# Second layer's dense stage of a two-layer attention and mixture-of-experts kernel: block 1 mixed behind block 0, and the engines' orders redone

## Chip, cores and metric

The kernel runs on one core of a Trainium2 chip. The metric is device time in microseconds (us) of one execution; several executions of the same kernel are timed, and their median is compared.

## What is computed

The input x is 16 sequences of 128 tokens with 128 features, in 32-bit floats, so 2048 tokens. Two layers follow one another, each with a conditioning step and a mixture of experts, and each adds its result to x:

```
x = x + FFN0(Attention0(x, side, lengths))     # 24 experts, the best 2 of each token, gelu, 512 hidden units
x = x + FFN1(Pool1(x, types))                  # 8 experts, the best 2, SwiGLU, 176 hidden units, and 2 shared experts

# Pool1
scores = tanh(x @ W1 + b1) @ v                                  # one number per token, 32 hidden units
mask   = l <= j, l >= j or l != j, by the sequence's type       # one 128 x 128 mask per sequence
p      = softmax(where(mask, scores along l, -1e30))
pooled = (p @ x) / count(mask)

# FFN1 of the pooled tokens t
s       = softmax(t @ gate_w.T);  w, i = top2(s);  w = 2.5 * w / sum(w)
experts = sum over the two of  w * (silu(t @ wg[i]) * (t @ wu[i])) @ wd[i]
shared  = (silu(t @ sg) * (t @ su)) @ sd                        # 352 hidden units
```

## The kernel before

One function holds a block of code for each engine: TensorE (PE), VectorE (DVE), ScalarE (ACT), GpSimd (POOL) and SyncE (SP). Each block is a list of calls in the order in which the engine works through them, and the engines meet at semaphores. Nothing reorders the calls at run time: an engine whose next call waits does nothing else meanwhile.

**First layer.** Attention goes over the 16 sequences. A gate then gives each token two of 24 experts, and POOL writes each token's row, by a scatter with indices, into its experts' regions in DRAM. The expert loop works on tiles of 128 rows: 24 base tiles, one for each expert, and then extra tiles for the experts that hold more than 128 rows, in rounds of four (RING = 4). PE multiplies up (L861) and down (L866), DVE adds the bias to each result tile (L1554), and POOL sends it back by scatters (send_results, L674) to the two rows that each token owns in the DRAM table ys. Each scatter that has landed adds 16 to one of the four semaphores y_out, the one of the tile's place in its round.

The planner is the DVE function read_table (from L1564). It runs while the base tiles do: DVE counts the tokens of each expert, a small multiplication on PE puts the extra tiles in a list, and read_table makes the words by which SP, PE and POOL find each round's tiles. Its last instructions make two numbers in `rounds`: the number of rounds of extra tiles, and the value that each y_out must have before block 0's results may be loaded. After block 0's four sequences DVE keeps each expert's count of tokens (cnt4); the bound is that of the base tiles alone if no count is over 128, and that of all rounds otherwise (L1576 to L1582). PE waits for plan_ready ahead of its tile's result at L866.

SP loads the weights and rows of the tiles: load_w1 (L498), the rows of base tiles at L516 and of extra tiles at L534. Between the two it reads `rounds` into registers (value_load, L523 and L524), and at each round three packed words.

**Second layer.** The 16 sequences are four blocks of four, k = 0 to 3. SP loads a block's result rows (load_y12, L495) into one of two buffers y12 and its input rows (load_xr, L492) into one of two buffers xr; POOL adds a residual to these (add_residual, L671). What SP waits for at that point of its order is this:

```
for r in ring:
    sp.wait_ge(y_out[r], whole)
load_y12(0)
for r in ring:
    sp.wait_ge(y_out[r], 16 * (E0 // RING) + 16 * nr)
load_y12(1)
for k in range(2, NB):
    sp.wait_ge(x2_ready, k - 1)
    load_xr(k)
    load_y12(k)
```

A block then passes through the engines in this chain, called the dense stage below:

- mixing (DVE, L1659 and L1664): the token's new value x2 from its two results, their gates and the residual.
- turn_x2 (PE, L927), keep_x2T (ACT, L1191), hidden (PE, L932), tanhs (ACT, L1197), scores_along (PE, L936): the scores of the pooling, along the free axis. 
- bend (DVE, L1673): the masks' bias is added and the maximum found. exps (ACT, L1204), weigh (DVE, L1681 to L1683): the weights.
- turn_weights (PE, L941), keep_pnT (ACT, L1211), pooled_turned (PE, L947), keep_plT (ACT, L1215), pooled_rows (PE, L954), keep_rows (ACT, L1220): the pooled tokens, turned and as rows.
- logits (PE, L960), choose (DVE, L1690 to L1704), ranks (PE, L967 to L971), find_places (DVE, L1709 to L1716), route_exps (ACT, L1227), route_gates (DVE, L1721 to L1728): the two experts of each token, its place in the expert's region, and its gates.
- send_rows (POOL, L701): eight scatters a block, which carry the pooled rows and gates to the experts' regions.
- shared(k, 0) to shared(k, 2) (PE, L981 and L982; silus on ACT, L1234; DVE, L1737), shared_down (PE, L990) and shared_sum (DVE, L1742): the shared experts, in three slices, added to x2.

In the trace x2 and the turned tiles appear as w_all, the pooled rows as rows_all, and the PSUM banks as bank. The chains of even and odd blocks use one PSUM bank each (ps_chain), so a block waits there for the block two before it; the tiles th, pn, pnT, ms and pickb exist once, so each block waits for the one before it as well. When all 32 scatters have landed and plan1 (DVE) has laid out the second layer's tiles, SP loads them (L559, L560) and the loop over the expert tiles begins, with PE turning a tile at L1056.

The order of the calls is written out by hand for PE (from L995), ACT (from L1236) and DVE (from L1764).

## Time and profile before

| | us |
|---|---|
| Median of 3 runs | 467.24 |
| Lowest and highest run | 465.13 and 468.09 |
| Profiled execution | 467.82 |
| Its span, first to last instruction | 465.9 |
| PE busy in the span | 381.9 (82%) |
| DVE busy | 267.9 (58%) |
| ACT busy | 245.6 (53%) |
| POOL busy | 197.9 (42%) |

The profile comes from one execution, and the durations below are its own. Times in a row of the timeline are counted from the span's start. The mark at the end of a row says how long the engine was idle ahead of the instruction and what ended that time; "remote" and "issue" stand where the trace names no instruction that did.

### The profile page before, as it was taken

To read this page: it belongs to the slowest core of one execution; us is meant where nothing else is said; L and a number is where in the kernel's file an instruction comes from. 1 tells how busy PE (TensorE), PEld (TensorE's weight loads), DVE (VectorE), ACT (ScalarE), POOL (GpSimd) and SP (SyncE) were. 2 spreads that over 40 slices of the span, in tenths; PEclk is the share of its full clock that TensorE was granted. 3 is DMA by queue.
4 is the path that set the end of the run, shared out by engine and by line. 5 is a ranking of instruction groups with operands and counts; after the bars stand their busy time and mean duration, and the time that the engine had idled before them with its cause. 6 is when DMAs were issued, how large, how long until landed. Compare 5 with 4: busy or idle time off the path is not lost.

```text
span 465.9 us, 10241 instructions
## 1 busy us (share of the span) xinstructions
PE 381.9 (82%) x2635; PEld 272.8 (59%) x2636; DVE 267.9 (58%) x1074; ACT 245.6 (53%) x742; POOL 197.9 (42%) x270
## 2 busy tenths in 40 slices
PE   3699999999999954999988874969786699888830
PEld 3356666665656524899988771544454466666620
DVE  4766788878887882766623244763536244444414
ACT  1388788878888823456545433655622133333310
POOL 3531245344533445355445551166065125555540
PEclk9999999999999975999999995888898879999985
DMA  7202998887677042677666623211010112222218
GB/s 170 45 26 63 393 290 208 203 205 176 151 198 155 14 122 86 169 193 207 162 182 159 185 86 114 67 46 35 13 46 33 49 35 79 66 68 68 57 24 256
DMA packets 61071, 57.13 MB, mean 123 GB/s; under 512 B 6042, under 2 KB 49703, under 8 KB 60768
## 3 DMA queue, kind: packets, MB, share of 16 engines
q1 hardware_dynamic: 56288, 48.10, 39.8%
q0 software_dynamic: 4736, 8.47, 5.3%
q8 instruction: 21, 0.34, 0.3%
q14 instruction: 26, 0.21, 0.2%
HBM read 36.12 MB, written 21.73 MB: 124 GB/s over the span
## 4 chain that ended last, share of the span: by engine, by line
PE 74%; DVE 8%; issue 7%; DMA 4%; ACT 3%; SPq 1%; another core or an unknown queue 1%; POOL 1%; POOLq 0%; DVEq 0%; ACTq 0%
PE bank L733 12%; PE bank L861 8%; PE bank L866 7%; PE bank L1063 7%; PE bank L742 6%; PE bank L756 5%; PE bank L1071 3%; PE bank L990 3%; PE bank L982 2%; PE bank L981 2%; PE bank L1081 2%; PE bank L786 1%; PE bank L1080 1%; PE bank L772 1%; PE bank L836 1%
## 5 line engine op out<-in xcount | busy, mean ns | idle before, releaser
L1108 ACT ACTIVATE ps<-bank,ntop 128x128 f32<-128x128 f32 x256 | 73.4, 378 | 12.6 <-DVE ntop L1368 12.6
L1175 ACT ACTIVATE hT<-bank,w 128x128 f32<-128x128 f32 x176 | 50.6, 368 | 47.3 <-PE bank L861 38.8
L733 PE MATMUL bank<-qexp 128*128 128x512 f32 x128 | 67.4, 608 | 3.2 <-POOL qexp L643 2.7
L713 POOL DMA_INDIRECT layer_outputs<-w_all x40 | 38.9, 972 | 48.9 <-DVE w_all L1828 39.9
L861 PE MATMUL bank<-xT,w 128*128 128x128 f32 x352 | 48.9, 283 | 7.1 <-issue 6.2
L742 PEld LDWEIGHTS bank<-ident,ps 128*128 128x128 f32 x256 | 31.9, 141 | 33.3 <-issue 29.6
L861 PEld LDWEIGHTS bank<-xT,w 128*128 128x128 f32 x352 | 44.1, 197 | 9.1 <-issue 8.0
L1117 ACT ACTIVATE pT<-bank 128x512 f32<-128x512 f32 x64 | 38.5, 602 | 20.4 <-PE bank L742 16.2
L1367 DVE TENSOR_REDUCE mx<-bank 128x4 f32<-128x512 f32 x64 | 43.8, 685 | 7.1 <-PE bank L733 5.7
L640 POOL TENSOR_TENSOR qexp<-kA,rowmask 128x512 f32<-128x512 f32 x16 | 16.6, 1038 | 72.9 <-DVE kA L1452 72.9
L866 PE MATMUL bank<-w_all,hT 128*128 x352 | 46.8, 276 | 0.7 <-DVEq L1583 0.5
L701 POOL DMA_INDIRECT layer_rows<-rows_all,places x32 | 31.4, 980 | 37.6 <-DVE rows_all L1728 17.3
L1063 PE MATMUL bank<-wgu,w_all 128*128 x80 | 35.8, 530 | 9.6 <-DVE w_all L1814 9.5
L866 PEld LDWEIGHTS bank<-w_all,hT 128*128 128x128 f32 x352 | 42.8, 192 | 1.2 <-issue 1.1
L1282 ACT ACTIVATE aux<-bank 128x176 f32<-128x176 f32 x40 | 12.7, 317 | 51.7 <-PE bank L1063 45.7
L742 PE MATMUL bank<-ident,ps 128*128 128x128 f32 x256 | 38.5, 273 | 0.3 <-ACT ps L1108 0.3
L655 POOL DMA_INDIRECT layer_rows<-rows_all,slots x32 | 31.5, 986 | 13.0 <-POOL slots L649 7.6
L674 POOL DMA_INDIRECT layer_outputs<-yb,idx x24 | 23.3, 970 | 27.3 <-issue 19.5
L1554 DVE TENSOR_TENSOR yb<-bank,aux 128x128 f32<-128x128 f32 x44 | 12.8, 292 | 33.2 <-PE bank L866 28.3
L674 POOL DMA_INDIRECT layer_outputs<-yb,row_r x20 | 19.7, 984 | 17.1 <-issue 11.1
L1828 DVE TENSOR_SCALAR w_all<-bank,w_all 128x128 f32<-128x128 f32 x40 | 13.9, 350 | 20.3 <-PE bank L1081 18.9
L1814 DVE COPY w_all<-bank 128x128 f32<-128x128 f32 x40 | 11.5, 289 | 20.6 <-PE bank L1056 14.5
(303 smaller groups left out, 782.8 us busy)
## 6 DMA issues: line engine op xcount, KB each, us to landing
w<-in_L_ffn_w_dram SPq DMA_DIRECT2D x44, 258.0 KB
layer_rows<-fill SPq DMA_DIRECT2D x10, 910.0 KB
w_all<-in_L_ffn_w_dram SPq DMA_DIRECT2D x24, 256.0 KB
qexp<-layer_outputs SPq DMA_DIRECT2D x8, 512.0 KB, 4.5
xt<-layer_rows SPq DMA_DIRECT2D x45, 65.0 KB
w_all<-layer_rows SPq DMA_DIRECT2D x40, 65.0 KB
xfT<-in_xfT_dram SPq DMA_DIRECT2D x16, 128.0 KB
layer_rows<-fill SPq DMA_DIRECT2D x1, 1560.0 KB, 10.4
```

Source lines behind the costliest of these rows:

```text
L655: g.indirect_dma_start(xs0_dram, bass.IndirectOffsetOnAxis(ap=slots[:, b, k:k + 1], axis=0), rows[k][:, b, :], None).then_inc(scattered_ea ...
L674: g.indirect_dma_start(ys_dram, bass.IndirectOffsetOnAxis(ap=at, axis=0), yb[r][:, :], None, bounds_check=YROWS - 1, oob_is_err=False).the ...
L713: g.indirect_dma_start(ys1_dram, bass.IndirectOffsetOnAxis(ap=xt1[r][:, P:P + 1].bitcast(U32), axis=0), yb1[r][:, :], None, bounds_check=Y ...
L733: pe.matmul(psA[g % 2][:, :], qexp[b % 2][:, g, :], kexp[b % 2].rearrange("p g k -> p (g k)"), start=True, stop=True).then_inc(a_in_ps, 1)
L742: m = pe.transpose(psT[g % 2][:, j * P:(j + 1) * P], ps[g % 2][:, j, :], ident[:, :])
L861: pe.matmul(banks[c][:, 0:P], w1[r][:, c * P:(c + 1) * P], xT[r % 2][:, :], start=True, stop=True).then_inc(hid_in_ps, 1)
L866: m = pe.matmul(banks[6 + r % 2][:, 0:P], hT[r % 2][:, c, :], w2(c), start=(c == 0), stop=(c == C0 - 1))
L1063: pe.matmul(banks[2 + j % 2][:, 0:2 * F1], xT1[j % 2][:, :], wgu1[:, bass.ds(e, 1), :].rearrange("p o f -> p (o f)"), start=True, stop=Tru ...
L1108: m = s.activation(ps[g % 2][:, t, :], psA[g % 2][:, t * P:(t + 1) * P], ACT.Exp, bias=ntop[:, h:h + 1])
L1117: s.activation(pT[g % 2][:, :], psT[g % 2][:, :], ACT.Identity).then_inc(pT_ready, 1)
L1175: s.activation(hT[r % 2][:, c, :], banks[c][:, 0:P], ACT.Gelu, bias=w1[r][:, F0 + c:F0 + c + 1]).then_inc(gelu_done, 1)
L1367: cm.link(v.tensor_reduce(ofg(mx), view, AX_X, ALU.max, negate=True))
```

## The change

The planner keeps the counts after block 0 and after block 1 (cnt_blk). For each of the two it finds the last extra tile of the list that belongs to an expert with over 128 rows by then, and from its place the rounds that have to be sent. So `rounds` has three numbers: the count of rounds and a bound for each of the two blocks. SP reads both bounds, and waits for each block by its own. DVE mixes into two buffers in turn (mix1, mix2).

```diff
@@ SP
-            whole = sp.value_load(rounds[0:1, 1:2], ...)
+            shares = [sp.value_load(rounds[0:1, k + 1:k + 2], ...) for k in range(2)]
...
-            for r in ring:
-                sp.wait_ge(y_out[r], whole)
-            load_y12(0)
+            for k in range(2):
+                for r in ring:
+                    sp.wait_ge(y_out[r], shares[k])
+                load_y12(k)
             for r in ring:
                 sp.wait_ge(y_out[r], 16 * (E0 // RING) + 16 * nr)
-            load_y12(1)
@@ PE, pooled_rows
+                pe.wait_ge(pnT_ready, k + 1)
@@ ACT, keep_pnT
                 if k >= 1:
+                    act.wait_ge(pl_in_ps, k)
                     act.wait_ge(ro_in_ps, k)
@@ DVE, counts of the first layer's gate
-                    if i - 6 == BLK - 1:
-                        v.tensor_tensor(cnt4[:, :], held[:, :], region_of[:, :], ALU.subtract).then_inc(cnt4_ready, 1)
+                    if i - 6 in (BLK - 1, 2 * BLK - 1):
+                        v.tensor_tensor(cnt_blk[:, (i - 6) // BLK, :], held[:, :], region_of[:, :], ALU.subtract).then_inc(cnt4_ready, 1)
@@ DVE, read_table
-                dve.wait_ge(cnt4_ready, 1)
+                dve.wait_ge(cnt4_ready, 2)
...
-                ct.link(v.tensor_reduce(most4[:, :], cnt4[:, :], AX_X, ALU.max))
                 ct.add(v.tensor_scalar(nti[:, 0:1], incl[:, E0 - 1:E0], float(RING - 1), None, ALU.add))
-                ct.link(v.tensor_scalar(most4[:, :], most4[:, :], float(P), 16.0, ALU.is_gt, ALU.mult))
-                ct.link(v.tensor_scalar(rounds[:, 0:1], nti[:, 0:1], 2, None, ALU.arith_shift_right))
-                ct.link(v.tensor_copy(rounds_f[:, 0:1], rounds[:, 0:1]))
-                ct.link(v.tensor_tensor(rounds_f[:, 1:2], rounds_f[:, 0:1], most4[:, :], ALU.mult))
-                ct.link(v.tensor_scalar(rounds[:, 1:2], rounds_f[:, 1:2], 16.0 * E0 / RING, None, ALU.add))
+                ct.link(v.tensor_scalar(over_i[:, :, :], cnt_blk[:, :, :], -1.0, None, ALU.add))
+                ct.add(v.tensor_scalar(rounds[:, 0:1], nti[:, 0:1], 2, None, ALU.arith_shift_right))
+                ct.link(v.tensor_scalar(over_i[:, :, :], over_i[:, :, :], 7, None, ALU.arith_shift_right))
+                ct.link(v.tensor_scalar(over_f[:, :, :], over_i[:, :, :], 0.0, None, ALU.max))
+                ct.link(v.tensor_tensor(ends_at[:, :, :], over_f[:, :, :], incl[:, :].unsqueeze(1).broadcast_to([P, 2, E0]), ALU.add))
+                ct.link(v.tensor_tensor(ends_at[:, :, :], ends_at[:, :, :], ntf[:, :].unsqueeze(1).broadcast_to([P, 2, E0]), ALU.subtract))
+                ct.link(v.scalar_tensor_tensor(out=ends_at[:, :, :], in0=over_f[:, :, :], scalar=0.0, in1=ends_at[:, :, :], op0=ALU.is_gt, op1=ALU.mult))
+                ct.link(v.tensor_reduce(need[:, :], ends_at[:, :, :], AX_X, ALU.max))
+                ct.link(v.tensor_scalar(need_i[:, :], need[:, :], float(RING - 1), None, ALU.add))
+                ct.link(v.tensor_scalar(need_i[:, :], need_i[:, :], 2, None, ALU.arith_shift_right))
+                ct.link(v.tensor_copy(need[:, :], need_i[:, :]))
+                ct.link(v.tensor_scalar(rounds[:, 1:3], need[:, :], 16.0, 16.0 * E0 / RING, ALU.mult, ALU.add))
```

The lists of calls of PE, ACT and DVE for the dense stage are written in another order. Three places show it; lines after the change are those of the changed kernel.

On DVE, at the start of the stage, a mixing is the two groups of four that write qexp and w_all, a bend the two that write qexp and nm, and a weigh the three that write sc_, rs_ and w_all. Before:

```order
L1659 SCALAR_TENSOR_TENSOR qexp<-qexp,g,xr 128x128 x4
L1664 SCALAR_TENSOR_TENSOR w_all<-qexp,g 128x128 x4
L1673 TENSOR_TENSOR qexp<-bank,poolbias 128x512
L1674 TENSOR_REDUCE nm<-qexp 128x4
L1768 MEMSET aux 128x80 x2
L1659 SCALAR_TENSOR_TENSOR qexp<-qexp,g,xr 128x128 x4
L1664 SCALAR_TENSOR_TENSOR w_all<-qexp,g 128x128 x4
L1681 TENSOR_TENSOR sc_<-psum_,count 128x4
L1682 RECIPROCAL rs_<-sc_ 128x4
L1683 TENSOR_TENSOR w_all<-qexp,rs_ 128x512
L1659 SCALAR_TENSOR_TENSOR qexp<-qexp,g,xr 128x128 x4
```

and after the change:

```order
L1668 SCALAR_TENSOR_TENSOR qexp<-qexp,g,xr 128x128 x4
L1673 SCALAR_TENSOR_TENSOR w_all<-qexp,g 128x128 x4
L1668 SCALAR_TENSOR_TENSOR qexp<-qexp,g,xr 128x128 x4
L1673 SCALAR_TENSOR_TENSOR w_all<-qexp,g 128x128 x4
L1682 TENSOR_TENSOR qexp<-bank,poolbias 128x512
L1683 TENSOR_REDUCE nm<-qexp 128x4
L1778 MEMSET aux 128x80 x2
L1668 SCALAR_TENSOR_TENSOR qexp<-qexp,g,xr 128x128 x4
L1673 SCALAR_TENSOR_TENSOR w_all<-qexp,g 128x128 x4
L1690 TENSOR_TENSOR sc_<-psum_,count 128x4
L1691 RECIPROCAL rs_<-sc_ 128x4
```

Block 1's mixing has moved from behind bend(0) to in front of it, directly behind block 0's; block 2's now stands ahead of weigh(0).

On PE, from the stage's first call: L927 is turn_x2, L932 hidden, L936 scores_along, L941 turn_weights, L947 pooled_turned, L960 logits, L954 pooled_rows. Before:

```order
L927 MATMUL bank<-ident,w_all 128x128 x4
L932 MATMUL bank<-w_all,second_w 32x512
L936 MATMUL bank<-th,second_w 128x512
L927 MATMUL bank<-ident,w_all 128x128 x4
L941 MATMUL bank<-ident,w_all 128x128 x4
L932 MATMUL bank<-w_all,second_w 32x512
L947 MATMUL bank<-w_all 128x128 x4
L936 MATMUL bank<-th,second_w 128x512
L960 MATMUL bank<-second_w,w_all 128x8 x4
L954 MATMUL bank<-w_all 128x128 x4
```

and after the change, where the same functions are L928, L933, L937, L942, L948, L962 and L956:

```order
L928 MATMUL bank<-ident,w_all 128x128 x4
L933 MATMUL bank<-w_all,second_w 32x512
L928 MATMUL bank<-ident,w_all 128x128 x4
L937 MATMUL bank<-th,second_w 128x512
L933 MATMUL bank<-w_all,second_w 32x512
L937 MATMUL bank<-th,second_w 128x512
L942 MATMUL bank<-ident,w_all 128x128 x4
L948 MATMUL bank<-w_all 128x128 x4
L956 MATMUL bank<-w_all 128x128 x4
L962 MATMUL bank<-second_w,w_all 128x8 x4
L942 MATMUL bank<-ident,w_all 128x128 x4
```

Block 1's turning, hidden and scores_along have moved ahead of block 0's turn_weights, and block 0's pooled_rows ahead of its logits.

On PE again, from turn_x2(3) to the logits of block 2, with the shared slices (L981 and L982) and shared_down(0) (L990, twelve instructions) between them. Before:

```order
L927 MATMUL bank<-ident,w_all 128x128 x4
L981 MATMUL bank<-w_all,second_w 128x512
L982 MATMUL bank<-w_all,second_w 128x512
L932 MATMUL bank<-w_all,second_w 32x512
L981 MATMUL bank<-w_all,second_w 128x512
L982 MATMUL bank<-w_all,second_w 128x512
L990 MATMUL bank<-wsd,w_all 128x128 x12
L941 MATMUL bank<-ident,w_all 128x128 x4
L936 MATMUL bank<-th,second_w 128x512
L947 MATMUL bank<-w_all 128x128 x4
L981 MATMUL bank<-w_all,second_w 96x512
L982 MATMUL bank<-w_all,second_w 96x512
```

and after the change, where a shared slice is L983 and L984 and shared_down L992:

```order
L928 MATMUL bank<-ident,w_all 128x128 x4
L983 MATMUL bank<-w_all,second_w 128x512
L984 MATMUL bank<-w_all,second_w 128x512
L933 MATMUL bank<-w_all,second_w 32x512
L992 MATMUL bank<-wsd,w_all 128x128 x12
L937 MATMUL bank<-th,second_w 128x512
L942 MATMUL bank<-ident,w_all 128x128 x4
L983 MATMUL bank<-w_all,second_w 128x512
L984 MATMUL bank<-w_all,second_w 128x512
L956 MATMUL bank<-w_all 128x128 x4
L948 MATMUL bank<-w_all 128x128 x4
L983 MATMUL bank<-w_all,second_w 96x512
```

Block 3's scores_along, block 2's turn_weights and shared_down(0) have moved ahead of the shared slice that stood in front of them, and pooled_rows(2) ahead of pooled_turned(2).

On ACT keep_x2T(1) and tanhs(1) have moved ahead of exps(0), exps(1) ahead of keep_plT(0), exps(3) ahead of keep_plT(2), and route_exps(1) ahead of tanhs(2); the calls of silus and keep_rows follow PE's order.

## Rows read from the trace of the kernel before

**Rows 1.** Windows, dense stage: us; busy PE, PEld, DVE, ACT, POOL; PEclk; DMA; GB/s

```profile
277.20:371.10 93.90, 68.88 (x312) 40.68 (x313) 48.21 (x214) 40.72 (x82) 35.93 (x37) 0.84 0.16 49
```

**Rows 2.** Timeline, POOL's scatters: start, us, engine, line, operation, [idle before <-releaser]

```profile
303.40 1.08 POOL L701 DMA_INDIRECT layer_rows<-rows_all,places  x1 [9.43 <-DVE rows_all L1728]
...
312.37 0.95 POOL L701 DMA_INDIRECT layer_rows<-rows_all,places  x1 [0.30 <-issue]
316.69 0.96 POOL L701 DMA_INDIRECT layer_rows<-rows_all,places  x1 [3.37 <-DVE rows_all L1728]
...
338.56 0.96 POOL L701 DMA_INDIRECT layer_rows<-rows_all,places  x1 [11.72 <-DVE places L1716]
```

**Rows 3.** Timeline of all engines at the end of the stage

```profile
365.04 6.21 SPq L560 DMA_DIRECT2D w_all<-layer_rows  x6
...
365.72 4.57 PE L990 MATMUL bank<-wsd,w_all 128*128 128x128 f32 x24 [2.85 <-DVE w_all L1737]
```

**Rows 4.** Timeline of DVE and PE, the planner's last instructions

```profile
195.02 0.16 DVE L1576 TENSOR_REDUCE most<-cnt 128x1 f32<-128x24 f32 x1
...
196.03 0.15 DVE L1582 TENSOR_SCALAR rounds<-rounds_f 128x1 int32<-128x1 f32 x1
...
196.48 1.15 PE L866 MATMUL bank<-w_all,hT 128*128 x8 [0.47 <-DVEq L1583]
```

**Rows 5.** Timeline of SP and PE around the start of the extra tiles

```profile
222.42 0.33 SPq L498 DMA_DIRECT2D w<-in_L_ffn_w_dram  x1
226.52 0.33 SPq L534 DMA_DIRECT2D xt<-layer_rows  x1
...
232.96 0.18 SPq L498 DMA_DIRECT2D w<-in_L_ffn_w_dram  x1
235.85 0.34 SPq L534 DMA_DIRECT2D xt<-layer_rows  x1
...
233.12 1.16 PE L861 MATMUL bank<-xT,w 128*128 128x128 f32 x8 [0.83 <-DMA w<-in_L_ffn_w_dram]
```

**Rows 6.** Timeline of DVE, ACT and PE, first and second block

```profile
278.48 1.17 DVE L1664 SCALAR_TENSOR_TENSOR w_all<-qexp,g 128x128 f32<-128x128 f32 x4
...
283.76 1.28 ACT L1204 ACT_TABLE_LOAD   x1
...
285.97 0.69 DVE L1673 TENSOR_TENSOR qexp<-bank,poolbias 128x512 f32<-128x512 f32 x1 [6.31 <-PE bank L936]
...
290.02 1.11 PE L927 MATMUL bank<-ident,w_all 128*128 128x128 f32 x4 [4.16 <-DVE w_all L1664]
...
292.07 1.92 PE L932 MATMUL bank<-w_all,second_w 128*32 128x512 f32 x2
```

**Rows 7.** Timeline of PE, DVE and ACT, around two groups of scatters

```profile
308.69 0.22 PE L971 MATMUL bank<-pickb,onesb 128*128 128x24 bf16 x3
...
308.84 1.12 PE L936 MATMUL bank<-th,second_w 32*128 32x512 f32 x2
...
312.10 0.19 DVE L1709 TENSOR_TENSOR rank<-bank,held 128x32 f32<-128x32 f32 x1 [4.03 <-remote]
...
313.54 0.69 DVE L1673 TENSOR_TENSOR qexp<-bank,poolbias 128x512 f32<-128x512 f32 x1 [0.24 <-remote]
...
326.75 0.60 ACT L1211 ACTIVATE w_all<-bank 128x512 f32<-128x512 f32 x1 [4.65 <-remote]
```

**Rows 8.** Timeline of DVE and PE, third block up to its turned weights

```profile
319.00 0.69 DVE L1683 TENSOR_TENSOR w_all<-qexp,rs_ 128x512 f32<-128x512 f32 x1
...
320.74 2.84 PE L990 MATMUL bank<-wsd,w_all 128*128 128x128 f32 x24
...
323.42 0.60 PE L941 MATMUL bank<-ident,w_all 128*128 128x128 f32 x4
323.91 0.69 DVE L1742 TENSOR_TENSOR w_all<-bank,w_all 128x512 f32<-128x512 f32 x1 [4.22 <-PE bank L990]
...
328.47 1.92 PE L981 MATMUL bank<-w_all,second_w 128*96 128x512 f32 x2
```

109 lines of the change are left out of this document (55 added, 54 removed).

## The prediction

> **What bounds the kernel now.** I read the stretches first, then POOL's timeline, then the last chain, then the waits of the stage in which the change lies. That stage is the second layer's dense part, from the last sum of the first layer to the first tile of the second layer's experts. It takes 93.9 us, and PE is busy for 68.9 of them at a mean granted clock of 0.84 [rows 1]: neither PE nor any other engine is full. POOL's rows show the skeleton. Its 32 scatters go out in four groups of eight, one per block. The first group starts at 303.40 and its last scatter at 312.37, 1.28 us from one to the next, so 10.2 us a group; in front of the second and the third group POOL sits idle for 3.37 and 11.72 us, each time until DVE has found a block's gates or places [rows 2]. The end is decided by PE, not by the scatters: SP issues the first tile load at 365.04, while shared_down(3) runs from 365.72 at the low clock for 4.57 us, and the stage ends at 371.10 [rows 1, 3]. So a gain has to bring the blocks' chains forward, the third block's above all, which has the 11.72 us in front of it.
>
> **The change part by part.** *The new bound for block 1's results.* The planner now gives one bound per block. What they are follows from the inputs: I put the reference's tokens through its first gate. After 4 batches no expert holds over 128 rows, so block 0 needs no extra round, as before. After 8 batches experts 0, 1 and 11 do (198, 130, 137); their extra tiles are places 1, 3 and 10 of the 19, so block 1 needs 3 of the 5 rounds. Those have been sent before SP reaches the wait, so block 1's results are loaded beside the last two rounds, and DVE mixes block 1 directly behind block 0.
>
> *What the planner costs.* read_table ends with 7 instructions, the first at 195.02 and the last at 196.03, 0.17 us from one to the next, and PE stands idle until plan_ready [rows 4]. Now there are 13, most of them linked and 48 columns wide. Six more are 1.0 us at 0.17 each, and 1.9 if width makes each 0.32; I take 1.4, between them. PE was already waiting 0.47 us there, so all of it is on the path, and nothing behind it gives it back: the tile loop runs with PE as its bound.
>
> *One more register load on SP.* Between the last base tile's weights (222.42) and the first extra tile (226.52) SP makes 5 register loads, 4.10 us; between two rounds (232.96 to 235.85) it makes 3, 2.89 us [rows 5]. So one costs about (4.10 - 2.89) / 2 = 0.6 us. PE already waits 0.83 us at 233.12 for weights that SP issued in this row, so 0.6 is added (bounds 0 and 0.6).
>
> *The order at the start of the stage.* Before, mixing(0) ends at 279.65, PE turns block 0, and block 1 comes only after bend(0): PE stands idle 4.16 us until mixing(1) is done, and then hidden(1) (1.92 at the low clock) and scores_along(1) (1.12, as its sister for block 2) stand inside block 0's chain, between its turned weights and its logits [rows 6, 7]. Now block 1 is mixed from 279.65 to 282.0 and its turning, hidden layer and scores fall where PE and DVE waited: mixing(1) is hidden by DVE's 6.31 us of waiting for bend(0). That takes 1.92 + 1.12 = 3.0 us out of block 0's chain. Against it, ScalarE has tanhs(1) ahead of exps(0), and the table load for Exp (1.28 us at 283.76), which lay in the wait for bend(0), now stands behind tanhs(1) on the path [rows 6]: exps(0) starts 0.5 us later if hidden(1) runs at the full clock and 2.7 later at the low one. I take 1.5. DVE's mixing(2) and mixing(3), now early, lie in its waits for PE; if not, another 1 to 2 us. So the first group of scatters starts 1.5 us earlier, at 301.9 (bounds 2.5 earlier, 1 later).
>
> *The second group.* Block 1's ranks stand on PE ahead of the shared part of block 0's third slice, and its gates ahead of bend(2) on DVE; both are found before the first group has been sent, so the second follows it at 312.1 instead of 316.69. By itself this frees POOL, which is not the bound.
>
> *The third group.* In the kernel before its chain starts with bend(2) at 313.54, when the results of scores_along(2), recorded as issued at 308.84 and hence due by 310, at last arrive; so did the ranks of block 1, recorded at 308.69, for which DVE waited 4.03 us until 312.10 [rows 7]. Both arrive as the first group of scatters ends. With the group 1.5 us earlier bend(2) starts at 312.0. From there to 338.56 it took 25.0 us, of which three pieces can go. (a) weigh(2) ended at 319.69, but PE reached turn_weights(2) at 323.42, behind the rest of a shared slice and shared_down(0): 3.7 us [rows 8]. (b) The turned weights arrived 2.7 us late, at 326.75 [rows 7]. (c) The shared slice ahead of logits(2) ran at the low clock, 1.92 us for the first of its two matmuls; at twice the clock it is 0.96, and I count 1.5 of the 1.9 that both would save [rows 8]. Together 7.9. The new order puts shared_down(0) ahead and turn_weights(2) directly behind scores_along(3), so I count most of (a), 2.7; half of (b), 1.3; and all of (c), as PE has less idle time in front: 5.5 us (bounds 0 and 7.9). On ScalarE exps(3) with a table load now stands ahead of keep_plT(2); that is why I do not take more. So the third group starts 1.5 + 5.5 = 7.0 us earlier, at 331.6.
>
> *The rest.* From the third group to the first tile of the experts it took 32.5 us (338.56 to 371.10); the same work follows in nearly the same order, and I leave it.
>
> *The sum*, against the profiled execution's 467.82: + 1.4 + 0.6 - 7.0 = - 5.0, so 462.8. That execution was 0.58 over the median of the runs, 467.24; so 462.2.
>
> *A rule weighed.* The late results of PE fall inside the groups of scatters each time [rows 2, 7], which looks as if POOL's sends held them up. Against this stands the Trainium skill, "SBUF — State Buffer", section "Who interferes with whom": PE and ACT never wait on anyone, and DMA traffic contends with no compute engine. By it the lateness has nothing to do with scatters in a row, the third rival below has no mechanism, and the sum stays at 462.2. The trace agrees in one place: shared_down(0), done at 323.58, reached DVE at 323.91, well inside the second group [rows 8]; the rule leaves the 4.03 us unexplained.
>
> *A rule against the change.* Over the stage the new order has 12 table loads on ScalarE where 10 stood. The row gives 1.28 us for one [rows 6], 2.6 for two. The Trainium skill, "ScalarE: Activation LUTs", section "What ACT_TABLE_LOAD costs", has 1.283 us for the load and 1.38 for a drain at each change of set: by it two more cost an estimated 5.3 us. The load agrees with the row; no row here shows a drain apart. ScalarE is busy for 40.7 of 93.9 us [rows 1], so I charge the path with the first load alone.
>
> **The rivals.** *The third group does not come earlier.* Only the 1.5 us at the start remain, if what PE no longer does in one wait it does in the next: - 1.5 + 2.0 = + 0.5, 467.7. For it: POOL's idle time is a wait for a chain over three engines, and moving one block's work forward pushes another's back. Against: 4.16 us of PE's idle time do go.
>
> *All of it goes, and the clock stays up.* The chain gives 7.9 instead of 5.5, and shared_down(3) runs in 2.84 us as shared_down(0) did instead of 4.57 (1.7 less) [rows 3, 8]: - 1.5 - 7.9 - 1.7 + 2.0 = - 9.1, 458.1. Against: the wait ahead of shared_down(3) remains, and the low clock stands behind the long waits in rows 3 and 6.
>
> *Slower: sixteen scatters in a row hold PE's results.* If results stay late as long as POOL sends without a break, bend(2) starts not at the end of the first group but of the second, 301.9 + 20.2 = 322.1, and the third group 25.0 - 5.5 = 19.5 later, at 341.6: + 3.0 and the 2.0 of planner and SP, 472.2. It decides from the point where bend(2) starts after 317.1 (then the gain is just spent) and makes the kernel 1% slower from 321.8 on. For it: both late results of rows 7 arrive when a group ends. Against: shared_down(0)'s result, which came on time within the second group [rows 8].
>
> *The bound does nothing.* If block 1 needed all rounds, mixing(1) would hold DVE ahead of bend(0) until its load lands. The counts above exclude it.
>
> **How the numbers follow.** Forecast 0.48 (its own range 458.5 to 466, by the bounds of its terms); third group not earlier 0.22; all of it 0.10; slower 0.20. A measurement of this kernel can tell about 1% from no change, 4.7 us: below 462.6 lie a little over half of the forecast, 0.30, the second rival, 0.10, and 0.02 of the others: faster 0.42. Above 471.9 lie 0.14, out of the slower rival. The rest is 0.44. The range leaves out the ends of the second and the last rival: 456.5 to 472.
>
> **What would show it.** plan_ready 1.4 us later beside PE's wait; PE's wait at the second extra tile 1.4 instead of 0.83; mixing(1) right behind mixing(0); first group about 1.5 earlier behind mixing(0), the second without a gap, the third at 52.0 us behind the end of mixing(0) instead of 58.9. I am wrong if bend(2) waits beyond the first group's end, if the first group starts later than before, or if the tail from the third group is longer than 32.5 us.

## The result

The changed kernel takes 470.01 us in the median of 42 runs, the kernel before 469.04 in the median of its own 42. The ratio is 1.0057, with a 95% interval of 1.0036 to 1.0079, so by the ratio the change costs about 2.7 us, where the prediction had a gain of 5.0. Ratios here compare only those executions of each kernel that lie within 1.5% of its fastest one: the medians of all executions lie 1.0 us apart, and the profiled executions of the changed kernel and of e1 below are above that limit. The profiled execution of the changed kernel took 472.64 us, 2.6 over its median (span 469.8); of the 3.9 us between the spans, 1.9 lie ahead of the planner's last instructions, where the two kernels do the same but for one small DVE instruction.

The window of the dense stage (columns as in rows 1; the stage starts at 281.16 now, with the first instruction of mixing(0)):

```profile
281.10:375.25 94.15, 71.46 (x312) 42.60 (x312) 47.18 (x214) 43.51 (x84) 35.93 (x37) 0.82 0.13 41
```

It is as long as before, 94.15 us against 93.90, with ScalarE busy for 2.8 us more and the clock lower, 0.82 against 0.84 [rows 1]. So all that was to be won in it is missing. POOL's timeline:

```profile
311.07 0.99 POOL L702 DMA_INDIRECT layer_rows<-rows_all,places  x1 [18.69 <-DVE rows_all L1737]
...
319.96 0.96 POOL L702 DMA_INDIRECT layer_rows<-rows_all,places  x1 [0.30 <-issue]
321.23 0.96 POOL L702 DMA_INDIRECT layer_rows<-rows_all,places  x1 [0.31 <-issue]
...
330.47 0.96 POOL L702 DMA_INDIRECT layer_rows<-rows_all,places  x1 [0.30 <-issue]
347.01 0.96 POOL L702 DMA_INDIRECT layer_rows<-rows_all,places  x1 [15.59 <-DVE rows_all L1737]
...
360.40 1.22 POOL L702 DMA_INDIRECT layer_rows<-rows_all,places  x1 [3.58 <-ACT rows_all L1223]
...
369.51 0.96 POOL L702 DMA_INDIRECT layer_rows<-rows_all,places  x1 [0.30 <-issue]
```

The first group starts 29.9 us behind the start of mixing(0), against 26.2 before (303.40 less 277.24) [rows 2]; the second follows without a gap, as forecast; and POOL then waits 15.59 us for the third, which starts 65.9 behind mixing(0) instead of 61.3. The forecast had it 7.0 earlier. The timeline of PE, then ScalarE, then DVE within the two groups shows where it went:

```profile
319.46 1.04 PE L933 MATMUL bank<-w_all,second_w 128*32 128x512 f32 x2
320.44 2.94 PE L992 MATMUL bank<-wsd,w_all 128*128 128x128 f32 x24
...
327.94 1.11 PE L942 MATMUL bank<-ident,w_all 128*128 128x128 f32 x4
...
326.16 0.68 ACT L1199 ACTIVATE th<-bank,rest_w 32x512 f32<-32x512 f32 x1 [4.30 <-remote]
...
334.19 0.60 ACT L1214 ACTIVATE w_all<-bank 128x512 f32<-128x512 f32 x1 [5.44 <-remote]
...
317.27 0.69 DVE L1682 TENSOR_TENSOR qexp<-bank,poolbias 128x512 f32<-128x512 f32 x1 [0.75 <-issue]
...
334.09 0.69 DVE L1751 TENSOR_TENSOR w_all<-bank,w_all 128x512 f32<-128x512 f32 x1 [11.09 <-remote]
334.70 0.68 DVE L1682 TENSOR_TENSOR qexp<-bank,poolbias 128x512 f32<-128x512 f32 x1
```

hidden(3) was done at 320.50, and its result reached ScalarE at 326.16, 5.7 us late; shared_down(0) was done at 323.38 and DVE, which waited 11.09 us for it, got it at 334.09, 10.7 late; turn_weights(2), done at 329.05, arrived at 334.19, 5.1 late. The sixteenth scatter ended at 331.43, and all that was outstanding came within 0.2 us at 334.1. In the kernel before, results were 2.7 to 3.6 us late [rows 7], and one of block 3's 4.6, beside its third group (345.46 to 350.08). bend(3) stands behind shared_sum(0) on DVE and so starts 53.5 us behind mixing(0) instead of 49.6. bend(2), at which the prediction looked, was not held: 317.27, 36.1 behind mixing(0) against 36.3 [rows 7].

The planner, with DVE's 13 instructions (first and last) and PE's wait:

```profile
196.92 0.13 DVE L1579 TENSOR_SCALAR nti<-incl 128x1 int32<-128x1 f32 x1
...
199.26 0.17 DVE L1591 TENSOR_SCALAR rounds<-need 128x2 int32<-128x2 f32 x1
...
199.72 1.15 PE L867 MATMUL bank<-w_all,hT 128*128 x8 [1.82 <-DVEq L1592]
```

PE waits 1.82 us instead of 0.47 [rows 4]: 1.35, against 1.4 forecast. But the wait has a second price, which this one profile does not show. Over the 5 us from the second group of multiplications behind it the granted clock is 1.00 here, as in the five profiles with the old planner, where PE waited 0.47 or 0.48 us; in the twelve other profiles with the new planner it is 0.66 to 0.70, so PE works in part at 1.2 GHz, and it reaches the same place in its order 1.3 to 1.5 us later. PE in e13, one of the experiments below:

```profile
198.04 1.20 PE L869 MATMUL bank<-w_all,hT 128*128 x8 [1.83 <-DVEq L1594]
199.30 2.05 PE L864 MATMUL bank<-xT,w 128*128 128x128 f32 x8
```

The second row's multiplications take 2.05 us; in the changed kernel's own profile the same ones, behind the same wait, take 1.13 (from 200.98).

The start of block 0's chain, ScalarE and then PE:

```profile
292.32 0.68 ACT L1199 ACTIVATE th<-bank,rest_w 32x512 f32<-32x512 f32 x1 [3.25 <-PE bank L933]
293.02 1.28 ACT L1206 ACT_TABLE_LOAD   x1
294.31 0.40 ACT L1206 ACTIVATE qexp<-qexp,nm 128x128 f32<-128x128 f32 x1
...
297.16 1.11 PE L942 MATMUL bank<-ident,w_all 128*128 128x128 f32 x4 [2.04 <-DVE w_all L1692]
298.96 2.07 PE L948 MATMUL bank<-w_all 128*128 128x128 f32 x8 [0.69 <-ACT w_all L1214]
300.82 1.91 PE L956 MATMUL bank<-w_all 128*128 128x128 f32 x8
302.53 1.71 PE L962 MATMUL bank<-second_w,w_all 128*128 128x8 f32 x8
```

ScalarE ends tanhs(1) at 293.00, loads the table for Exp, and starts exps(0) at 294.31, 13.2 us behind mixing(0); before it was 10.2. And PE, which idled 2.0 us until the weights were there, stays at the low clock: pooled_turned(0) takes 2.07 us, pooled_rows(0), which now stands ahead of logits(0), 1.91, and logits(0) 1.71.

The end of the stage, on PE:

```profile
369.70 2.94 PE L992 MATMUL bank<-wsd,w_all 128*128 128x128 f32 x24 [1.40 <-DVE w_all L1746]
375.29 0.30 PE L1058 MATMUL bank<-ident,w_all 128*128 128x128 f32 x1 [2.65 <-DMA w_all<-layer_rows]
```

shared_down(3) runs at 2.94 us instead of 4.57 [rows 3] and the tile waits 2.65 us for its load, behind the scatters: from the third group to the first tile it takes 28.3 us instead of 32.5. So in the two profiles the parts add up: 1.35 at the planner, 0.7 from there to the stage, 4.5 later with the third group and 4.3 won back behind it, 2.3 us in all.

### The profile page after: what moved, and what is told of

It reads as the page before. It is cut to its first block, busy times and chain, and to the rows that moved or that the text cites. A ratio compares the mean times of both kernels' runs of the same rounds, so it can differ in the third digit from the quotient of the medians.

```text
span 469.8 us, 10257 instructions
## 1 busy us (share of the span) xinstructions
PE 387.6 (83%) x2635; PEld 276.3 (59%) x2636; DVE 269.6 (57%) x1081; ACT 249.2 (53%) x744; POOL 198.4 (42%) x270
## 4 chain that ended last, share of the span: by engine, by line
PE 71%; issue 6%; DVE 5%; DMA 5%; ACT 4%; another core or an unknown queue 3%; POOL 2%; SPq 2%; POOLq 0%; DVEq 0%; ACTq 0%
PE bank L734 12%; PE bank L862 8%; PE bank L867 8%; PE bank L1065 7%; PE bank L743 5%; PE bank L757 4%; PE bank L1073 3%; PE bank L984 2%; PE bank L983 2%; PE bank L787 2%; PE bank L1082 2%; POOL layer_rows L702 1%; PE bank L1083 1%; PE bank L773 1%
## 5 line engine op out<-in xcount | busy, mean ns | idle before, releaser
L1110 ACT ACTIVATE ps<-bank,ntop 128x128 f32<-128x128 f32 x256 | 73.6, 380 | 13.1 <-DVE ntop L1371 13.1
L1285 ACT ACTIVATE aux<-bank 128x176 f32<-128x176 f32 x40 | 12.7, 318 | 47.8 <-PE bank L1065 41.0
L675 POOL DMA_INDIRECT layer_outputs<-yb,idx x24 | 23.4, 974 | 29.9 <-issue 16.6
L1823 DVE COPY w_all<-bank 128x128 f32<-128x128 f32 x40 | 11.6, 289 | 23.6 <-PE bank L1058 15.4
```

The costliest lines, as they stand in the source:

```text
L675: g.indirect_dma_start(ys_dram, bass.IndirectOffsetOnAxis(ap=at, axis=0), yb[r][:, :], None, bounds_check=YROWS - 1, oob_is_err=False).the ...
L1110: m = s.activation(ps[g % 2][:, t, :], psA[g % 2][:, t * P:(t + 1) * P], ACT.Exp, bias=ntop[:, h:h + 1])
```

## The experiments

Times in the table are microseconds behind the start of mixing(0) of the same profile, taken from its timeline; the stage ends with PE's first turning of an expert tile. Medians and ratios go with the kernel before on the same chip. Each place stands for one execution: e1 runs the stage in the order of before, and its third group still starts 3.7 us earlier and its stage ends 1.1 later than in the profile of before. So a difference of that size between two profiles says little by itself.

| kernel | first group | bend(3) | third group | end of stage | median, before | ratio (95%) |
|---|---|---|---|---|---|---|
| before | 26.2 | 49.6 | 61.3 | 93.9 | | |
| changed | 29.9 | 53.5 | 65.9 | 94.1 | 470.0, 469.0 | 1.0057 (1.0036 to 1.0079) |
| e1 planner alone | 27.0 | 47.7 | 57.6 | 95.0 | 464.7, 463.2 | 1.0045 (1.0002 to 1.0088) |
| e2 early mixing, old orders | 26.7 | 46.2 | 57.2 | 92.3 | 465.7, 463.2 | 1.0047 (1.0007 to 1.0087) |
| e3 changed, second group held | 27.7 | 41.3 | 57.8 | 84.8 | 460.9, 463.2 | 0.9982 (0.9943 to 1.0020) |
| e4 before, sixteen in a row | 36.4 | 45.0 | 64.8 | 98.5 | 469.6, 463.2 | 1.0162 (1.0114 to 1.0210) |
| e6 changed, pause by fours | 27.2 | 40.6 | 56.2 | 84.8 | 463.5, 470.2 | 0.9865 (0.9805 to 0.9925) |
| e8 e3 with the old start | 28.2 | 47.0 | 63.7 | 91.3 | 470.6, 470.2 | 1.0026 (0.9990 to 1.0061) |
| e9 before, pause by fours | 26.5 | 42.9 | 52.7 | 80.8 | 454.8, 462.3 | 0.9910 (0.9868 to 0.9951) |
| e10 changed, pause by twos | 27.9 | 41.3 | 59.4 | 93.5 | 469.8, 462.3 | 1.0228 (1.0166 to 1.0291) |
| e11 e2, pause by fours | 26.0 | 42.4 | 52.2 | 80.9 | 457.9, 462.3 | 0.9977 (0.9931 to 1.0023) |
| e13 e6 again | 27.7 | 41.1 | 54.6 | 83.4 | 461.6, 461.1 | 1.0056 (1.0018 to 1.0093) |
| e14 e13 with the old end | 28.5 | 44.0 | 54.4 | 83.1 | 460.7, 461.1 | 0.9973 (0.9934 to 1.0013) |
| e15 before, pause by eights | 26.6 | 46.0 | 57.0 | 89.3 | 461.4, 461.1 | 0.9964 (0.9921 to 1.0007) |
| e16 e9 again | 26.9 | 43.3 | 52.9 | 81.1 | 454.3, 461.1 | 0.9856 (0.9820 to 0.9892) |

**The parts of the change.** e1 gives the kernel before the new read_table and SP's second load, and waits for block 0 by its bound:

```diff
-            whole = sp.value_load(rounds[0:1, 1:2], ...)
+            shares = [sp.value_load(rounds[0:1, k + 1:k + 2], ...) for k in range(2)]
...
-                sp.wait_ge(y_out[r], whole)
+                sp.wait_ge(y_out[r], shares[0])
```

> The kernel before, with the longer planner and SP's second register load alone; block 1 still waits for all rounds and no order is changed. My sum says + 1.4 for the planner (196.19 to 199.43 stands in the two profiles, of which 1.9 lie ahead of it) and + 0.6 for SP, so 2.0 us, ratio 1.004 (1.002 to 1.006). The rival, that the whole loss of 0.57% sits in these fixed costs and the orders are worth nothing, wants 1.0057 here as well. If the orders themselves lose time, this one comes out under 1.004.

Measured 1.0045, 2.1 us with an interval from 0.1 to 4.1: the fixed cost of the sum fits, and so does the rival's 1.0057. The profiles say more. From PE's first work behind the planner to mixing(0) it takes 79.7 to 81.0 us in the five with the old planner and 81.4 to 83.0 in the thirteen with the new one, 82.3 in e1: with the 1.35 of the wait itself the fixed cost is some 3 us, of which the clock behind the wait has up to 1.5. e2 adds SP's loads and mixing() of the changed kernel, and one move on DVE:

```diff
             mixing(0)
+            mixing(1)
             cb.join()
...
             dve.wait_ge(ht1_zero, 2)
-            mixing(1)
             weigh(0)
```

> The kernel before, with the planner, the bound of its own for block 1 and mixing(1) behind mixing(0), but PE's and ScalarE's orders and the rest of DVE's as they were. Theory 1 (the new orders cost what the early block brings): mixing(1) no longer stands behind bend(0), PE's 4.16 us of waiting ahead of turn_x2(1) shrink, turn_weights(0) comes up to 3 us sooner, the first group of scatters starts 24 to 26 us behind the start of mixing(0) (26.16 before, 29.91 after the change), and the time is 1.000 to 1.003 of the kernel before. Theory 2 (early mixing itself does harm, since block 1 gets in block 0's way): the first group starts at 28 us or more and the ratio is 1.005 or more.

Neither came: 26.7 and 1.0047, as e1. Early mixing under the old orders shows neither good nor harm. The rest of the change, its orders, then seems worth next to nothing as well (1.0057 against 1.0047, on two chips); the next runs show a gain and a loss in it.

**Rows of scatters.** e3 holds the changed kernel's second group back:

```diff
             for k in range(NB):
+                if k == 1:
+                    pool.wait_ge(bend_ready, NB)
                 send_rows(k)
```

> The changed kernel with one wait more: POOL starts the second group of scatters only when bend(3) is done. Theory A (sixteen scatters in a row hold PE's results back): hidden(3)'s and shared_down(0)'s results, 5.6 and 10.7 us late in the changed kernel, come at most 4 us late; bend(3) starts at 46 us or less behind the start of mixing(0) instead of 53.5, the third group at 56 to 61 instead of 65.9, and the time falls by 4 to 8 us, ratio 0.988 to 0.998. Theory B (PE's order makes them late, the scatters only lie beside it): bend(3) stays at 53 or so, the second group starts 13 us later and pushes the third to 64 or beyond, ratio 1.005 or more.

e4 makes a row of sixteen in the kernel before:

```diff
             for k in range(NB):
+                if k == 0:
+                    pool.wait_ge(places_ready, 2)
+                    pool.wait_ge(gates1_ready, 2)
                 send_rows(k)
```

> The kernel before, with one wait more: POOL keeps the first group until block 1's places and gates are found, so that sixteen scatters go out in a row, from 38.5 to 59 us behind the start of mixing(0). Nothing else moves, and the last of them would be out before the third group's places are found at 60.6. Theory A: PE's results of that stretch (turn_weights(2), scores_along(3), pooled_turned(2)) arrive 5 to 11 us late instead of at most 3, the third group starts 65 us or more behind mixing(0) instead of 61.3, ratio 1.006 to 1.02. Theory B: the third group stays within 1.5 us of 61.3 and the ratio within 0.998 to 1.003; with the results of rows 7 now ahead of every scatter it could even be earlier.

Theory A holds in both directions. DVE in e3, with shared_sum(0) and bend(3), and then a result that was due within the second group:

```profile
321.09 0.69 DVE L1753 TENSOR_TENSOR w_all<-bank,w_all 128x512 f32<-128x512 f32 x1
322.14 0.69 DVE L1684 TENSOR_TENSOR qexp<-bank,poolbias 128x512 f32<-128x512 f32 x1 [0.36 <-PE bank L939]
...
335.27 0.19 DVE L1720 TENSOR_TENSOR rank<-bank,held 128x32 f32<-128x32 f32 x1 [3.79 <-remote]
```

POOL, ScalarE and DVE in e4:

```profile
312.46 0.99 POOL L701 DMA_INDIRECT layer_rows<-rows_all,places  x1 [19.55 <-DVE rows_all L1731]
...
322.60 0.96 POOL L701 DMA_INDIRECT layer_rows<-rows_all,places  x1 [0.30 <-issue]
...
340.81 0.96 POOL L701 DMA_INDIRECT layer_rows<-rows_all,places  x1 [8.41 <-DVE places L1719]
...
320.93 0.60 ACT L1214 ACTIVATE w_all<-bank 128x512 f32<-128x512 f32 x1 [4.13 <-remote]
325.88 0.60 ACT L1218 ACTIVATE w_all<-bank 128x512 f32<-128x512 f32 x1 [4.36 <-remote]
...
335.07 0.19 DVE L1693 COPY l<-bank 128x32 f32<-128x32 f32 x1 [12.09 <-remote]
```

In e3 bend(3) starts 12.3 us sooner than in the changed kernel, hidden(3)'s and shared_down(0)'s results are on time, and the stage is 9.3 shorter in the profile. In time e3 is 3.8 us under e1 by the medians on one chip; its ratio, 0.9982, is at the upper end of what theory A wanted. In e4 the logits of block 2, done 7.5 us earlier, reach DVE at 335.07, after 12.09 us of waiting and 2.7 us behind the last scatter of the row (332.41): the third group is later though nothing but POOL's start was moved, and the median is 6.4 us above that of the kernel before on the same chip. The third group was expected at 65 or later and came at 64.8; the turned weights and pooled tokens of block 2, expected 5 us and more late, were 3.1 and 2.2 late.

**What in a scatter holds them.** e5 keeps all scatters behind the chains:

```diff
+            pool.wait_ge(plan1_ready, 1)
             for k in range(NB):
                 send_rows(k)
```

> The changed kernel with all 32 scatters kept back until plan1 is done, so that no scatter runs beside the blocks' chains; the scatters then take some 41 us alone, ahead of the first tile, so the whole time rises by 25 to 35 us and says nothing. Theory A (scatters in a row hold PE's results): no result of PE in the stage is over 0.5 us late, bend(3) starts at 40 us or less behind the start of mixing(0) (41.3 with the second group kept back, 53.5 in the changed kernel), block 2's gates and places are found by 54. Theory B (something else of the chain, such as the fetch of code or ScalarE's order, makes them late): late results of 2 us and more stay.

e7 adds to this, in SP's order ahead of its wait for plan1, plain copies of the same rows:

```diff
+            for k in range(NB):
+                sp.wait_ge(ro_ready, k + 1)
+                sp.wait_ge(places_ready, k + 1)
+                sp.wait_ge(gates1_ready, k + 1)
+                for t in range(BLK):
+                    b = BLK * k + t
+                    for s in range(2):
+                        sp.dma_start(spare[(2 * b + s) * P:(2 * b + s + 1) * P, :], rows[s][:, b, :]).then_inc(w_att, 16)
```

> The kernel with the scatters last, in which SP copies the same rows of each block to an unused place in DRAM by 32 plain DMAs at the moments at which POOL's scatters went out in the changed kernel. The time as a whole says nothing here either. If the bytes and the landings hold PE's results, they are late by 2 us and more inside these copies too. If it is POOL's own work on a scatter with indices, no result is over 0.5 us late and bend(3) stands as with the scatters last.

and e12 has the same copies in POOL's order instead (g.dma_start).

> As with SP's plain copies beside the chains, the scatters last, but the 32 plain copies are issued by POOL itself. If the indices are what matters, PE's results come within 0.5 us as with SP's copies; if any DMA that POOL makes holds them, they are 2 us and more late and bend(3) starts at 46 or later behind mixing(0) instead of 41. The time as a whole says nothing.

DVE's shared_sum(0) and bend(3) in e5, in e7 with SP's row for its copies, and in e12 with POOL's:

```profile
321.33 0.69 DVE L1752 TENSOR_TENSOR w_all<-bank,w_all 128x512 f32<-128x512 f32 x1 [0.88 <-PE bank L993]
322.39 0.69 DVE L1683 TENSOR_TENSOR qexp<-bank,poolbias 128x512 f32<-128x512 f32 x1 [0.36 <-PE bank L938]
```

```profile
308.08 38.65 SPq L560 DMA_DIRECT2D spare_rows<-rows_all  x32
...
321.17 0.69 DVE L1763 TENSOR_TENSOR w_all<-bank,w_all 128x512 f32<-128x512 f32 x1 [0.88 <-PE bank L1004]
322.22 0.69 DVE L1694 TENSOR_TENSOR qexp<-bank,poolbias 128x512 f32<-128x512 f32 x1 [0.36 <-PE bank L949]
```

```profile
308.81 4.34 POOL L715 DMA_DIRECT2D spare_rows<-rows_all  x8 [15.99 <-DVE rows_all L1748]
314.92 4.24 POOL L715 DMA_DIRECT2D spare_rows<-rows_all  x8 [1.77 <-DVE rows_all L1748]
...
321.36 0.69 DVE L1762 TENSOR_TENSOR w_all<-bank,w_all 128x512 f32<-128x512 f32 x1 [0.88 <-PE bank L1003]
322.41 0.69 DVE L1693 TENSOR_TENSOR qexp<-bank,poolbias 128x512 f32<-128x512 f32 x1 [0.36 <-PE bank L948]
```

Without scatters beside them shared_down(0)'s result comes on time, and so it does beside the plain copies, from SP and from POOL. So it is neither the bytes nor POOL's issue of a DMA as such, but its scatters with indices. The same kernels show it once their scatters begin: shared_down(3), done at 354.87 in e5 and 354.71 in e7 behind the sixth scatter, reached DVE 2.6 us late, at 357.42 and 357.33; in e12, done beside the fourth, it came on time. bend(3) starts 41.1 to 41.4 behind mixing(0), 1.4 more than I expected at most; block 2's places and gates are found at 51.6 and 53.1 in e5, by 54 as expected. SP's copies went out faster than the scatters, and POOL's eight took 4.3 us instead of 10.2, so a slower row of plain copies was not tried. Each of the three was executed once and took 489 to 491 us, as the scatters then stand alone ahead of the first tile.

**Pauses in the row.** e6 lets four scatters land before the next (e13 is the same kernel, later):

```diff
                                              rows[s][:, b, :], None).then_inc(rows_sent, 16)
+                    if t % 2 == 1:
+                        pool.wait_ge(rows_sent, 32 * (b + 1))
```

> The changed kernel in which POOL waits after every four scatters until all have landed (they land 1.6 to 2.6 us behind their issue), so that a block's eight take some 13 us instead of 10.2. If the lateness builds up along a row, a pause lets it run off: late results of at most 3 us, bend(3) at 42 to 47 behind mixing(0), ratio 0.994 to 1.002 to the kernel before. If it comes from the number of scatters in a stretch and not from the row, the results stay 5 us and more late, bend(3) at 50 or later, ratio 1.004 or more.

e10 does so after every two (without the line with t), e9 is the kernel before with e6's lines, e11 is e2 with them.

> The changed kernel with a pause after every two scatters, so that a block's eight take some 15 to 17 us. If the lateness builds up along a row, even the 1.3 and 2.5 us that the pause after four left go; but the groups of blocks 2 and 3 take 5 us longer each, and the last one lies on the path to the first tile: bend(3) at 40 to 41 behind mixing(0), ratio 0.985 to 0.997. If the lateness were set by the number of scatters alone, it would be as with fours.

> The kernel before with the pause after every four scatters alone. Theory 1 (the pause is worth what the late results cost, and the change is worth nothing): without late results the third group starts 4 to 6 us earlier (55 to 57 behind mixing(0) instead of 61.3), the ratio is 0.985 to 0.991, no higher than that of the changed kernel with the same pause (0.9865). Theory 2 (the early block is worth the 7 us of my forecast as soon as the results come on time): this kernel stays at 0.993 or more, and the changed one with the pause beats it by 3 us and more.

> Early mixing under the orders of before, with the pause after every four scatters. It stands between the kernel before and the changed one, all three with the pause: if the new orders are worth something once the results come on time, it is slower than the changed one with the pause (0.9865) by 2 us and more, ratio 0.991 or above; if the orders are worth nothing, it lies within 0.984 to 0.990.

POOL in e9 (the first scatter of each four in block 0, then of each block), and DVE's shared_sum(0) and bend(3):

```profile
303.79 1.08 POOL L701 DMA_INDIRECT layer_rows<-rows_all,places  x1 [9.72 <-DVE rows_all L1730]
...
310.25 0.96 POOL L701 DMA_INDIRECT layer_rows<-rows_all,places  x1 [1.59 <-DMA layer_rows<-rows_all,places]
...
316.86 0.96 POOL L701 DMA_INDIRECT layer_rows<-rows_all,places  x1 [1.87 <-DMA layer_rows<-rows_all,places]
...
329.92 0.96 POOL L701 DMA_INDIRECT layer_rows<-rows_all,places  x1 [1.97 <-DMA layer_rows<-rows_all,places]
...
342.72 0.96 POOL L701 DMA_INDIRECT layer_rows<-rows_all,places  x1 [1.58 <-DMA layer_rows<-rows_all,places]
...
318.66 0.69 DVE L1744 TENSOR_TENSOR w_all<-bank,w_all 128x512 f32<-128x512 f32 x1 [2.60 <-PE bank L992]
...
320.15 0.69 DVE L1675 TENSOR_TENSOR qexp<-bank,poolbias 128x512 f32<-128x512 f32 x1 [0.20 <-PE bank L938]
```

By fours bend(3) comes at 40.6 in e6, sooner than expected, and the late results shrink to 1.3 us at most in e9 (2.5 in e6); by twos none over 0.5 is left. So the lateness builds up along a row. But POOL then becomes the bound: its groups start 12.8 to 13.1 us apart in e9 and 15.4 to 15.8 in e10, whose last scatter ends at 370.35, and the whole gain is gone: e10 is 2.3% slower than the kernel before, where 0.3 to 1.5% faster was expected. e9 is faster than the kernel before, with its third group even earlier than theory 1 had it: without the change the pause is worth 4 us by e9's ratio and 7 by e16's below (7.6 and 6.8 by the medians). e11 beside it on one chip is 3.2 us slower in the median: 1.35 at the planner, 1.5 from there to mixing(0), and little else.

**The orders once more.** Ratios of one kernel on two chips differ (e6 0.9865, e13 1.0056), because the kernel before took 470.2 on one and 461.1 on the other, while the medians of e6 and e13 lie 2 us apart. So the last four ran on one chip; e11's ratio, which would speak for the new orders beside e6's, says nothing beside e13's median of 461.6 against its own 457.9. The changed kernel without a pause did not run on either chip, so what the pause is worth to it in time is not shown: by the ratios it is 1.9% (e6) or nothing (e13). e14 is e13 with the orders of PE (from behind hidden(3)), ScalarE (from behind silus(1, 0)) and DVE (from behind shared_sum(0)) as before the change; e15 pauses behind each block only, and e16 is e9's kernel.

```diff
@@ e15
                                              rows[s][:, b, :], None).then_inc(rows_sent, 16)
+                pool.wait_ge(rows_sent, 32 * BLK * (k + 1))
```

> The changed kernel with the pause after every four scatters once more, beside the kernel before with the same pause on one chip. In the profiles its stage takes 84.8 us and that of the kernel before with the pause 80.8; with the planner's and SP's 2.0 it should be 4 to 6 us slower than that one (0.9 to 1.3% of the time). If the profiles mislead and the new orders are worth something once the results come on time, it is no slower.

> The changed kernel with the pause, and the orders of PE, ScalarE and DVE from block 2's weights on as they were before the change; the first half keeps the new orders. If the loss of the new orders lies in block 2's second half (pooled_rows(2) and a shared slice ahead of its logits, exps(3) with a table load ahead of keep_plT(2), its gates behind another slice), block 2's gates and places are found at 50 to 53 us behind mixing(0) as in the kernel before with the pause (51.8), not 55.4, the stage takes 80 to 82 us, and the time is 3 to 5 us under that of the changed kernel with the pause. If the loss lies in the first half, nothing changes.

> The kernel before with one pause behind each block's eight scatters, in place of one behind each four. If the lateness builds up within a row of eight as the trace of before shows (3.2 and 3.6 us at the end of the first group, 2.7 in the second), these late results stay and only rows of sixteen are excluded, which the kernel before seldom had: ratio 0.995 to 1.002. If waiting for the landing as such is what helps, it is near the kernel before with fours, 0.991 or less; its groups then take 1.6 us less each.

> The kernel before with the pause after every four, on the chip on which the other three run: 0.987 to 0.995 of the kernel before, and the fastest of the four unless the changed kernel with the old end comes within 2 us of it (it has the planner's 2.0 more and block 1 mixed earlier).

With results on time the changed kernel is slower than the kernel before by 7.2 us (461.55 and 454.30), more than the 4 to 6 expected. The old end brings 0.8 of the 3 to 5 expected: that idea falls. With the pause POOL's groups follow each other 12.7 to 14.0 us apart from the first one on, so POOL sets the pace. e13's first group starts 0.8 us later than e16's, its pauses ahead of the third add 0.9, and its stage is 2.3 longer. Ahead of the stage it loses 1.35 at the planner and 2.6 from there to mixing(0), 1.4 of them by the low clock behind the planner's wait. That is 6.2 of the 7.2. e16, at 0.9856, is a little faster than expected. A pause by eights leaves results up to 4.0 us late and a third group at 57.0: a block's own eight are already a row.

**The start of block 0.** e8 puts the old start into e3: on PE turn_weights(0) and pooled_turned(0) ahead of scores_along(1), and logits(0) ahead of pooled_rows(0); on DVE weigh(0) ahead of mixing(2) and choose(0) ahead of weigh(1) and mixing(3); and on ScalarE

```diff
             keep_x2T(1)
-            tanhs(1)
             exps(0)
             keep_pnT(0)
-            exps(1)
+            tanhs(1)
             keep_plT(0)
-            keep_rows(0)
-            keep_pnT(1)
+            exps(1)
             route_exps(0)
+            keep_rows(0)
             silus(0, 0)
+            keep_pnT(1)
             keep_plT(1)
```

> The changed kernel with the second group kept back until bend(3), and with block 0's start put right where the profile of the change shows my sum to fail: ScalarE runs exps(0) ahead of tanhs(1) again, PE turns block 0's weights ahead of scores_along(1) and makes its logits ahead of its pooled rows. If the late first group comes from those three places, it starts at 23 to 25.5 us behind mixing(0) instead of 27.7 (with the second group kept back alone), the stage takes 81 to 84 us instead of 84.8, and the ratio to before is 0.988 to 0.997. If instead the clock alone made the start slow (PE's rows stand at the low level until 302), the first group stays at 27 or later and the ratio at 0.998.

The first group came at 28.2 and not earlier, so these three places alone aren't the cause. exps(0) did start 3.4 us sooner (290.76, 9.7 behind mixing(0), against 13.1 in e3) and DVE's choose(0) 1.9 sooner, but PE ran without a longer pause at the low clock from block 0's turned weights to its ranks, with scores_along(1), pooled_rows(0) and a shared slice between them, and the ranks came no sooner. After that bend(2), at 38.3, waited 2.65 us for a late result.

## Why the prediction failed

It forecast 462.2 us, 5.0 less than before; measured are 2.7 more. By its steps:

- The planner's wait (1.4) was right: it grew by 1.35. That nothing else follows from it failed: in twelve of thirteen profiles PE's clock falls behind the longer wait, which costs another 1.3 to 1.5 us. For SP's load (0.6) its row from the last base weights to the first extra tile grew from 4.10 to 4.88 us, but the sign I had named did not come: PE's wait at the second extra tile was 0.42 us and not 1.4.
- "The first group of scatters starts 1.5 us earlier" failed. It started 3.7 later in the profile of the change, and 1.0 to 1.7 later in four others of the same orders (e3, e6, e10, e13). By the rows the 3.0 us taken out of block 0's chain came back as pooled_rows(0), which I had not counted ahead of logits(0), and as PE's work at the low clock; e8, which put the order back, did not bring the group forward, so the cause is not shown; exps(0) was 2.3 us later behind bend(0) than before, inside my 0.5 to 2.7 but not my 1.5.
- The second group, without a gap and with its places found earlier, was right. I counted it at nothing, "by itself this frees POOL". It was the price: it made a row of sixteen scatters.
- "5.5 us (bounds 0 and 7.9)" for the third block failed at piece (b). I had the late results shrink by half; they grew, to 5.7, 5.1 and 10.7 us. From bend(2) to the third group it took 29.7 us, not 19.5. With the pause this stretch is 20.7 in e13 (54.6 less 33.9), near my 19.5. But the kernel before has 19.3 then (52.9 less 33.6 in e16), so that gain was never the new orders' own.
- The slower rival had the mechanism, with a chance of 0.20, but the wrong place: bend(2) was out in time, and what was held was the work behind it, tanhs(3), shared_sum(0) and block 2's turned weights. In time it came to + 2.7 in place of its + 5.0.
- "The rest ... I leave it" missed 4.3 us of gain from the third group to the first tile: the shared experts' work was done by then, and shared_down(3) ran at the high clock, the 1.7 us that the second rival had. Without it the loss would have been larger.
- The first rival, with + 0.5, is as near in time. Its outcome, that the third group does not come earlier, is what happened; its reason, that work moved forward pushes other work back, was only part of it.

The rule that I weighed against the slower rival, from the Trainium skill, "SBUF — State Buffer", section "Who interferes with whom", is that PE never waits on anyone and DMA never contends with a compute engine. The section is on the engines' ports to SBUF, and my step from it to "has nothing to do with scatters in a row" went further than it does. The plain copies of e7 and e12 fit the rule. Beside POOL's scatters with indices PE's results come up to 10.7 us late, so the measurement decides; whether a port has a part in it no run shows. I had taken the rule as evidence against the 4.03 us that rows 7 showed.

The rule on table loads, from the Trainium skill, "ScalarE: Activation LUTs", section "What ACT_TABLE_LOAD costs", adds a drain of 1.38 us at a change of set. In the rows above tanhs(1) ends at 293.00, the load runs from 293.02 to 294.30, and exps(0) starts at 294.31, so the engine's own rows show none; ScalarE's busy time rose by 2.8 us, two loads and little more.

What stays open: what in a scatter with indices holds PE's results, and whether PE's multiplications themselves end late beside it or only their signals, which PE's rows do not tell; why the first group starts later; and 1.0 of the 7.2 us between e13 and e16.

## What to carry to other kernels

A wait that no instruction of the trace explains is a price to be put on the path, not a nuisance to be halved: when a change makes an engine's bursts of work longer or denser, ask what the trace shows others to suffer beside such a burst. An engine that is freed and is not the bound may still do harm by running without a break, and a pause in it (here two lines, 0.9 to 1.4% of the time of the kernel before) can be worth more than a new order of everything else. And when work is moved out of a chain, write down what stands in its place and at which clock it runs. A wait of TensorE that is made longer can cost twice: here 1.35 us of waiting and up to 1.5 of work at the low clock behind it.

## What was not expected of the hardware

- During POOL's scatters with indices, 1.27 us apart, PE's results reach the other engines late: in rows of eight by 2.7 to 3.6 us [rows 7] and at most 5.2 (e2, pooled_rows(3), 345.04 to 350.25), in rows of sixteen by up to 10.7. After the two rows of sixteen they came out together, 2.7 us behind the end of the last scatter (331.43 to 334.1 in the changed kernel, 332.41 to 335.07 in e4). ScalarE's results were on time in the same stretch: its exps(2), done at 321.87, started DVE at 321.90, and its th of 326.84 started PE at 326.89.
- Four scatters and a pause of 1.6 to 2.0 us leave 1.3 us of it in e9, and 2.5 in e6; two and a pause leave none over 0.5.
- Behind PE's wait of 1.82 or 1.83 us for the planner the granted clock, over 5 us from its second group of multiplications on, was 0.66 to 0.70 in twelve profiles and 1.00 in one; behind a wait of 0.47 or 0.48 it was 1.00 in all five.
- With the pause the kernel before also spreads less: 452.8 to 455.5 us in 6 runs of e16, against 454.3 to 468.3 in 29 without it on the same chip.
